# A recommender tower: y in two arrangements, ten feature slots, and tiles 3 to 8 copied in f32

## The edit

Layer 1 used 20 arrangements of the features (the last of them half empty) times one arrangement of y, the first 64 rows of layer 0's output written twice. Now there are ten slots of features and two arrangements of y, the second of them with neighbouring quarters swapped, so that ten slots times two give 20 chunks. The steps of layer 1 take each pair of slots once with either y. The second y is four more ScalarE activations of 32 rows per tile. Where the operand comes through PSUM (tile 0), one replication serves two steps. Each DMA run now moves the slots of a partition as one contiguous piece.

Tiles 3 to 8 have no split into bf16 parts and no replication. Their gathered rows are padded to 32 features per group, VectorE transposes them in f32 ("turned"), ScalarE's queue writes 39 rows twice to the scratch array, and all ten slots and the bent arrangement are loaded from there. Layer 0 of tile 3 now comes by DMA too, and the order of tile 2's sequence becomes that of tile 3: eight steps of layer 1, four of layer 0, two of layer 1.

```diff
-STRIDE = 11
-THIRDS = 3
-K0 = THIRDS * F
-C0, C1 = 7, 20
-COPIES = 5
-ROTATIONS = [0] + list(range(18, 0, -3)) + list(range(16, 0, -3)) + list(range(17, 0, -3)) + [C1 - 1]
-HALF_SLOT = C1 - 1
-assert sorted(ROTATIONS) == list(range(C1)) and set(ROTATIONS[:C0]) == set(range(0, 3 * C0, 3))
+DIRECT = 3
+QUARTER, SLOTS = 32, 10
+C0, C1 = 7, 2 * SLOTS
+COPY_ROWS, REPEATS = 2 * F, 2
 
 
 S0, S1 = (C0 + 1) // 2, C1 // 2
 
-RUNS = [(1, 4), (4, 7), (7, 10), (10, 13), (13, 16), (16, 19), (19, 20)]
+
+
+STEPS1 = [(0, 0), (1, 0), (0, 1), (1, 1), (2, 0), (2, 1), (3, 0), (3, 1), (4, 0), (4, 1)]
+assert sorted(STEPS1) == [(j, v) for j in range(SLOTS // 2) for v in range(2)]
+
+RUNS = [(1, 4), (4, 7), (7, 10)]
...
-PREPARE = {1: ((0, -1), (0, -1), (0, 1)), 2: ((1, 1), (1, 2), (1, 4)), 3: ((2, 0), (2, 1), (2, 2)),
-           4: ((2, 10), (2, 11), (2, 12)), 5: ((3, 8), (3, 9), (3, 11)), 6: ((4, 5), (4, 6), (4, 8))}
-PREPARE.update({k: ((k - 2, 3), (k - 2, 4), (k - 2, 6)) for k in range(7, NT)})
+PREPARE = {1: ((0, -1), (0, -1), (0, 1)), 2: ((1, 1), (1, 2), (1, 4)), 3: ((2, 4), None, None),
+           4: ((2, 10), None, None), 5: ((3, 9), None, None), 6: ((4, 6), None, None)}
+PREPARE.update({k: ((k - 2, 4), None, None) for k in range(7, NT)})
...
-def rotated(p, k):
-    return (p + STRIDE * k) % F
-
-
-def layer1_feature(p, slot):
-    return rotated(p % H1 if slot == HALF_SLOT else p, ROTATIONS[slot])
-
-
-def first_copy_row(slot):
-    r, c = ROTATIONS[slot] % THIRDS, ROTATIONS[slot] // THIRDS
-    return F + STRIDE * r - 6 * c
+def window(p):
+
+    return p % QUARTER + SLOTS * (p // QUARTER)
+
+
+def feature(p, slot):
+    return (window(p) + slot) % F
+
+
+def row_of_y(p, v):
+    return (p + QUARTER * v) % H1
...
 def bent(p):
-    return (p - STRIDE * (THIRDS - 1 - p // F)) % F
+
+    q = p // QUARTER
+    back = C0 * q if q < 3 else 0 if window(p) < F else C0 if window(p) < F + C0 + 3 else 2 * C0
+    return (window(p) - back) % F
+
+
+BENT_PIECES = [(0, QUARTER, 3), (96, 9, 1), (105, 10, 1), (115, 13, 1)]
...
+def slots_of(layer, i):
+    j = STEPS1[i][0] if layer else i
+    return [s for s in (2 * j, 2 * j + 1) if s < (SLOTS if layer else C0)]
+
+
+def steps_with(slot):
+    return [i for i in range(S1) if slot in slots_of(1, i)]
...
-    return LAST_ORDER if t == NT - 1 else LATE_ORDER if t == 3 else ORDER
+    return LAST_ORDER if t == NT - 1 else LATE_ORDER if t in (2, 3) else ORDER
...
-    return t == 0 or (t in (1, 2, 3) and layer == 0)
-
-
-def by_dma(t, j):
-
-    return t > 0 and not all(in_psum(t, 1, s // 2) for s in range(*RUNS[j]))
+    return t == 0 or (t in (1, 2) and layer == 0)
+
+
+def replicates(t, layer, i):
+
+    return in_psum(t, layer, i) and not (layer and STEPS1[i][1])
...
+        wide_rows = sb("wide_rows", [128, 2, 32 * D], f32)
+        turned = sb("turned", [128, COLS], f32)
...
-        rots = [sb(f"rots{k}", [128, 1 + C1, COLS], f32) for k in range(2)]
-        y2 = sb("y2", [128, 2, COLS], f32)
+        rots = [sb(f"rots{k}", [128, (1 + SLOTS) * COLS], f32) for k in range(2)]
+        y2 = sb("y2", [128, 2, 2, COLS], f32)
...
                 for j, (lo, hi) in enumerate(RUNS):
-                    if not by_dma(t, j):
-                        continue
                     if t >= 3:
 
-                        sp.wait_ge(z_made, number[(t - 2, 1, (hi - 1) // 2)] + 1)
-                    r = H1 if lo == HALF_SLOT else 128
-                    src = bass.AP(tensor=copies.tensor, offset=t * COPIES * F * COLS + first_copy_row(lo) * cols(t),
-                                  ap=[[cols(t), r], [6 * cols(t), hi - lo], [1, cols(t)]])
-                    sp.dma_start(rot(t, lo, hi)[0:r], src).then_inc(rots_in(t, j)[0], 16)
+                        sp.wait_ge(z_made, number[(t - 2, 1, steps_with(hi - 1)[-1])] + 1)
+                    if t >= DIRECT and j == 0:
+
+                        for p, n, q in BENT_PIECES:
+                            src = bass.AP(tensor=copies.tensor, offset=(t * COPY_ROWS + bent(p)) * cols(t),
+                                          ap=[[(SLOTS - C0) * cols(t), q], [cols(t), n], [1, cols(t)]])
+                            sp.dma_start(bent_of(t)[p:p + q * n, :], src).then_inc(rots_in(t, j)[0], 16)
+                        lo = 0
+                    w = (hi - lo) * cols(t)
+                    src = bass.AP(tensor=copies.tensor, offset=t * COPY_ROWS * COLS + lo * cols(t),
+                                  ap=[[SLOTS * cols(t), 128 // QUARTER], [cols(t), QUARTER], [1, w]])
+                    sp.dma_start(rot(t, lo, hi), src).then_inc(rots_in(t, j)[0], 16)
...
+        def last_use(n):
+
+            t, layer, i = order[n]
+            return number[(t, layer, steps_with(slots_of(layer, i)[0])[-1])] if layer else n
...
-                for c, s in enumerate(chunks(layer, i)):
+                for c, s in enumerate(slots_of(layer, i)):
                     last = nc.tensor.matmul(to[:, c, 0:cols(t)], sels[:, s, :], ep_of(t), start=True, stop=True)
...
-                    r = (H1 if s == HALF_SLOT else 128) if layer else K0
-                    weights = w1s[0:r, s, :] if layer else w0s[0:r, s, :]
-                    last = nc.tensor.matmul(acc(layer, t)[:, 0:cols(t)], weights, z[0:r, n % NZ, c, 0:cols(t)],
+                    weights = w1s[:, s, :] if layer else w0s[:, s, :]
+                    last = nc.tensor.matmul(acc(layer, t)[:, 0:cols(t)], weights, z[:, n % NZ, c, 0:cols(t)],
...
-                    if in_psum(t + 1 - layer, layer, i):
+                    if replicates(t + 1 - layer, layer, i):
                         replicate(n)
...
             def copy_features(t):
-                base = rots[t % 2][:, 1, 0:cols(t)]
+                base = rot(t, 0, 1)
                 act.wait_ge(base_made, t + 1)
-                act.dma_start(copy_rows(t, 0, K0), base[0:K0, :]).then_inc(copied[t % 2], 16)
-                act.dma_start(copy_rows(t, K0, COPIES * F - K0), base[0:COPIES * F - K0, :]).then_inc(copied[t % 2], 16)
+                for row, p, n in ((0, 0, 32), (32, 98, 30), (62, 45, 9)):
+                    act.dma_start(copy_rows(t, row, n), base[p:p + n, :]).then_inc(copied[t % 2], 16)
+
+            def copy_turned(t):
+                act.wait_ge(ep_made, t + 1)
+                for g in range(GROUPS):
+                    lo, hi = PER_GROUP * g, min(PER_GROUP * (g + 1), F)
+                    src = turned[32 * g:32 * g + hi - lo, :].unsqueeze(1).to_broadcast([hi - lo, REPEATS, COLS])
+                    to = bass.AP(tensor=copies.tensor, offset=(t * COPY_ROWS + lo) * COLS,
+                                 ap=[[COLS, hi - lo], [F * COLS, REPEATS], [1, COLS]])
+                    act.dma_start(to, src).then_inc(copied[t % 2], 16)
...
-                    nc.scalar.activation(y2[half, t % 2, 0:w], acc(0, t)[0:H1, 0:w], ACT.Relu, bias=bias0[0:H1, :])\
+                    nc.scalar.activation(y2[half, t % 2, 0, 0:w], acc(0, t)[0:H1, 0:w], ACT.Relu, bias=bias0[0:H1, :])\
                         .then_inc(y0_out, 1)
+                for q in range(4):
+                    to, by = slice(q * QUARTER, (q + 1) * QUARTER), slice((1 - q % 2) * QUARTER, (2 - q % 2) * QUARTER)
+                    nc.scalar.activation(y2[to, t % 2, 1, 0:w], acc(0, t)[by, 0:w], ACT.Relu, bias=bias0[by, :])\
+                        .then_inc(y0_swapped, 1)
...
-            prepare(3)
             layer1_out(1)
-            base_out(3)
-            copy_features(3)
+            copy_turned(3)
             for t in range(2, NT):
-                if t + 2 < NT:
-                    prepare(t + 2)
                 if t == MLP_T:
                     dense_in(0)
                     mlp_out(0)
                     mlp_out(1)
-                if 4 <= t < NT - 2:
-                    base_out(t + 2)
-                    copy_features(t + 2)
...
+                if layer and STEPS1[i] == (0, 1):
+
+                    dve.wait_ge(y0_swapped, 4 * (t + 1))
+                if in_psum(t, layer, i):
+                    made = step_of_operand(n)
+                    dve.wait_ge(rep_done, psum_rank[made] + 1)
+                    operand = slot(("step", made))[:, 0:w, 0:c]
                 else:
                     for j in runs_of(layer, i):
                         if (t, j) not in waited:
                             waited.add((t, j))
                             dve.wait_ge(*rots_in(t, j))
-                    operand = rot(t, 2 * i, 2 * i + w)[0:r, :, :]
+                    first_slot = slots_of(layer, i)[0]
+                    operand = rot(t, first_slot, first_slot + w).rearrange("p (k c) -> p k c", k=w)
                 if n >= NZ:
 
                     dve.wait_ge(w_done, n - NZ + 1)
-                factor = y2[:, t % 2, 0:c] if layer else bent_of(t)[0:r, :]
-                nc.vector.tensor_tensor(z[0:r, n % NZ, 0:w, 0:c], operand,
-                                        factor.unsqueeze(1).to_broadcast([r, w, c]), ALU.mult).then_inc(z_made, 1)
```

(159 more changed lines are left out.)

## The computation

```python
e = jnp.stack([tbl_f[ids[:, f]] for f in range(39)], axis=1)         # (2048, 39, 16)
def cin_layer(h, h0, W, b):
    z = jnp.einsum('bhd,bmd->bhmd', h, h0).reshape(B, -1, 16)
    return relu(jnp.einsum('oc,bcd->bod', W, z) + b[None, :, None])
y0 = cin_layer(e, e, W0, b0)                                          # 128 rows out
y1 = cin_layer(y0[:, :64], e, W1, b1)                                 # 64 * 39 products in
h = concat([sum_d(concat([y0[:, 64:], y1])), dense_ctx], axis=1)      # 208
out = relu(relu(h @ W_top1 + b_top1) @ W_top2 + b_top2) @ W_top3
```

## Baseline

| What | Before |
|---|---|
| median of 3 runs | 237.0 us |
| the profiled execution | 238.21 us, span of the slowest core 236.4 us |
| spans of the 8 cores | 229.9 to 236.4 us |
| TensorE (PE) busy | 217.7 us, 92% |
| VectorE (DVE) busy | 160.3 us, 68% |
| ScalarE (ACT) busy | 45.3 us, 19% |
| DMA traffic | 44.33 MB, 27,528 packets; mean 188 GB/s |

### Profiler output for the unedited kernel

The page is one execution under the profiler, slowest core; times in us unless marked ns, Lnnn a source line. Parts: engine busy times, 40 slices in busy tenths (PEclk is TensorE's granted clock), DMA queues, the critical chain, the costliest instruction groups (busy, mean ns, idle before and its releaser), DMA issues.

```text
span 236.4 us, 1924 instructions; the slowest of 8 cores (229.9 to 236.4 us)
## 1 busy us (share of the span) xinstructions
PE 217.7 (92%) x633; PEld 106.0 (45%) x633; DVE 160.3 (68%) x181; ACT 45.3 (19%) x85; POOL 94.5 (40%) x84
## 2 busy tenths in 40 slices
PE   0277779999999999999989999999999999999996
PEld 0035567756344434443434344434443663434444
DVE  4066647696787993877479999495969864199212
ACT  2011302404300610106113201310121210310011
POOL 2763737655474698867857982000000000000000
PEclk9997999999999999999999999999999999999999
DMA  5635269029998996993699599999948960000000
GB/s 109 190 79 158 36 144 281 7 71 236 318 346 218 293 375 173 305 362 91 153 280 378 152 274 318 331 163 317 369 150 237 387 197 0 0 0 3 0 0 0
DMA packets 27528, 44.33 MB, mean 188 GB/s; under 512 B 4004, under 2 KB 8729, under 8 KB 27518
## 3 DMA queue, kind: packets, MB, share of 16 engines
q1 hardware_dynamic: 22470, 40.18, 53.2%
q0 software_dynamic: 2560, 0.66, 5.2%
q10 hardware_dynamic: 2488, 3.37, 4.1%
HBM read 41.20 MB, written 3.00 MB: 187 GB/s over the span
## 4 chain that ended last, share of the span: by engine, by line
PE 81%; DMA 7%; DVE 4%; issue 3%; ACT 2%; ACTq 1%; another core or an unknown queue 1%; DVEq 0%
PE ps L431 70%; PE ps L417 4%; DMA selb<-sel_bent 3%; DMA rots<-copies 3%; DVE z L719 2%; PE ps L485 2%; DMA copies<-rots 1%; ACT y L600 1%; PE ps L469 1%; PE ps L453 1%; PE ps L502 1%; PE ps L407 1%; PE ps L408 1%; ACTq L653 1%
## 5 line engine op out<-in xcount | busy, mean ns | idle before, releaser
L431 PE MATMUL ps<-z,w1s 128*128 128x512 f32 (+3 forms) x360 | 145.1, 550 | 0.0
L379 POOL DMA_INDIRECT rows<-tables,idx x80 | 94.3, 1179 | 48.7 <-issue 20.2
L719 DVE TENSOR_TENSOR z<-rots,y 128x1024 f32<-128x1024 f32 (+1 forms) x80 | 87.7, 1150 | 22.4 <-ACT y L600 17.8
L431 PEld LDWEIGHTS ps<-z,w1s 128*128 128x128 f32 (+1 forms) x360 | 66.1, 190 | 71.0 <-issue 64.5
L431 PE MATMUL ps<-z,w0s 117*128 117x512 f32 (+1 forms) x126 | 53.1, 560 | 0.6 <-DVE z L719 0.6
L431 PEld LDWEIGHTS ps<-z,w0s 117*128 117x128 f32 x126 | 24.0, 197 | 23.4 <-issue 21.0
L719 DVE TENSOR_TENSOR z<-rots 117x1024 f32<-117x1024 f32 (+1 forms) x20 | 20.9, 1084 | 12.9 <-issue 7.0
L600 ACT ACTIVATE y<-ps,bias 64x512 f32<-64x512 f32 (+1 forms) x18 | 11.4, 634 | 56.9 <-PE ps L431 56.2
L719 DVE TENSOR_TENSOR z<-ps,rots 117x512 f32<-117x512 f32 (+2 forms) x16 | 13.2, 855 | 11.1 <-PE ps L417 5.5
L417 PE MATMUL ps<-ep,sels 128*128 128x256 bf16 (+1 forms) x48 | 11.2, 311 | 5.5 <-DVE z L719 4.2
L485 PE MATMUL ps<-top1b 128*128 128x512 bf16 x13 | 4.5, 504 | 10.2 <-DMA selb<-sel_bent 10.2
(11 more groups left out here) (52 smaller groups left out, 51.8 us busy)
## 6 DMA issues: line engine op xcount, KB each, us to landing
rots<-copies SPq DMA_DIRECT2D x42, 768.0 KB, 12.8
rots<-copies SPq DMA_DIRECT2D x6, 384.0 KB
copies<-rots ACTq DMA_DIRECT2D x7, 234.0 KB
rows<-tables,idx POOLq DMA_INDIRECT x80
copies<-rots ACTq DMA_DIRECT2D x7, 156.0 KB
w1s<-w_all SPq DMA_DIRECT2D x1, 896.0 KB
rots<-copies SPq DMA_DIRECT2D x7, 128.0 KB
top<-wt SPq DMA_DIRECT2D x1, 512.0 KB
```

The source lines that it names most:

```text
L379: pool.indirect_dma_start(rows[:, t, j * D:(j + 1) * D], None, tables, bass.IndirectOffsetOnAxis(ap=idx[:, at:at + 1], axis=0))\
L431: last = nc.tensor.matmul(acc(layer, t)[:, 0:cols(t)], weights, z[0:r, n % NZ, c, 0:cols(t)], start=first_step and c == 0, stop=final and ...
L719: nc.vector.tensor_tensor(z[0:r, n % NZ, 0:w, 0:c], operand, factor.unsqueeze(1).to_broadcast([r, w, c]), ALU.mult).then_inc(z_made, 1)
```

## Expected

TensorE was taken to bound the kernel. From 237.0 us, 5.2 for bf16 replication and 1.0 for waits on VectorE came off and a 1.5 us stall was added: 232.3 us, range 229 to 236.5.

## Measured

New time over old: 1.277, so slower.

The changed kernel takes 304.07 us (median of 10 runs, 301.28 to 314.58) against 237.23 us for the kernel before (10 runs). The ratio is 1.277, with a 95% interval of 1.272 to 1.283: it is 67 us slower, where 232.3 us was forecast. All eight cores take longer alike, with spans of 292.0 to 301.6 us. In some executions of any of these kernels the cores of one die take some per cent longer, and the ratios given here leave those executions out.

The account below looks back on a forecast made before the run.

Parts of the forecast that it names:

- The step that failed: DMA loads: counted among the rest with slack, carrying half the loads per tile, after a share of 0.95 from 60 to 75 us.
- The weak point: Layer 0 of tile 3, now loaded by DMA: one stall of about 1.5 us expected, with a 1.91 us VectorE sum behind it.
- The stated way to end slower: Tile 3's load takes 12.8 us after a 4 us write; TensorE starves some 8 us: 239 us; slower had chance 0.11.
- The cover: Between tile 3's transpose and first use: eight minus five tile 2 steps plus VectorE's lead, some 8 to 10 us of TensorE.
- The saving on TensorE: bf16 replication matmuls removed, 19 wide at 0.21 us and ten narrow at 0.12 us: 5.2 us less.
- the slack that was claimed: Swapped y: four more activations of about 0.68 us, some 4 us behind layer 0, needed only by the third step.

## Looking back

### Why the prediction was wrong

**The main cause: each load of feature slots runs on 4 of the 16 DMA engines.** In the changed kernel a load's outermost dimension is 4 (quarters of 32 partitions), and it moves some 90 to 110 GB/s at a DMA share of 0.3. A tile's 2.6 MB then take about 25 us, and TensorE waits 63.9 us for its operands. With the same loads cut into one per quarter, so that the outermost dimension counts 32 rows, and bytes, rows and pieces unchanged, the kernel took 242.6 us instead of 304.1, so 61 of the 67 us hang on this. With two quarters per load (outermost 2) it took 456.4 us at 53 GB/s. With the outermost 4 kept but the pieces cut back to 2 KB it stayed at 299.8 us. The Trainium skill states the rule, in "DMA: Bandwidth & Descriptors", section "Why a DMA increments its semaphore by 16 and not by 1": the number of engines is the largest number up to 16 that divides the size of the slowest dimension on both sides. By that rule 128 partitions against 4 quarters give 4 engines, 64 against 2 give 2, and 32 against 32 give 16. The traces agree, with DMA shares of 0.27 to 0.32, 0.13 and about 1.0.

**The step that failed** gave DMA slack: it "carries half the loads per tile", where its share had been 0.95 before. The bytes did fall, from 44.33 to 26.65 MB, but the rate was assumed to stay. The diff showed the outermost dimension on the HBM side changing from 128 rows to 4 quarters, and that was not read. Here the DMA's rate hung on the access pattern (53, 105 and 204 GB/s at an outermost 2, 4 and 32), and the pattern was part of the change.

**The weak point was named in the right place and made far too small.** A single stall of about 1.5 us was expected ahead of layer 0 of tile 3. In the changed kernel that stall is 17.0 us, and more like it follow at the next tiles (63.9 us in 16 waits), since each transpose waits behind the loads of the tile before. The stated way to end slower, a late load that costs some 8 us in all and gives 239 us, is close to the kernel with one load per quarter (one stall of 10.2 us, 242.6 us), but it did not foresee the 304 us, because it took the old landing time as its worst case.

**The stall that stays with all engines in use was mis-sized too.** In the kernel with one load per quarter it was 10.2 us against 1.5 forecast. The cover was right: 8 to 10 us of TensorE's work were expected behind tile 3's transpose, and TensorE went on for 9.4 us (61.14 to 70.5 us). The chain was not: from the transpose to the first product took 18.2 us (61.14 to 79.34 us), of which waiting for the first loads takes 9.9. The forecast also left out the clock behind such a stall, an estimated 3 us. Starting the chain four steps earlier in that kernel took the waits at the products from 10.4 to 7.1 us in the mean of the cores, and the kernel from 1.7% above the kernel before to 0.8% below (interval 1.6% below to level), or from 1.4% to 0.6% above by the medians of all runs. So the late start is worth 2 to 6 us, and some of the stall stays.

**The saving on TensorE may well be there, but no run isolated it.** 5.2 us of bf16 replication were to go. In the kernel with one load per quarter PE is busy 212.5 us against 217.7 before, a difference of 5.2 us, though its busy time also holds the estimated 3 us of lower clock. A sum of the times gives 239.4 (before, same chip) - 5.2 + 10.2 = 244.4, less about 2 us of shorter waits at the replications (4.2 before, 2.2 now), so 242.4 against 242.6 measured. With the 3 us of clock it would be 245.4, so part of this agreement is luck. The sum also mixes cores and proves nothing.

**The second arrangement of y had nearly the slack that was claimed.** Its four extra activations per tile (19.0 us of ScalarE in all for the wide tiles) held VectorE up for 2.4 us in the changed kernel. For the wide tiles none of them stands on the chain that ended last; in the narrow tiles, near 34 us, three of them do, at about 0.47 us each, which the forecast had not counted. In the kernel with one load per quarter VectorE waits 0.4 us for those of tile 2, on core 3, ahead of tile 3's transpose, and so on the chain into the stall.

### What to carry to other kernels

A DMA's cost is not its bytes alone: when a diff rewrites the access pattern of a load, read its outermost dimension on both sides before its size. Here a count of 4 instead of 128 made the kernel 67 us slower while the bytes fell by 40%, and 61 of them came back when the count was 32. Read a long DMA wait together with the DMA share. In the changed kernel the share beside the wait was 0.3, and the cause was few engines per load; in the kernel with one load per quarter it was near 1, so all engines were already in use. And when a load is moved onto the critical path, add up its whole chain from the first producer (here transpose, store, issue, load: 18 us) against the work that lies between (9.4 us).

### What the runs showed of the hardware that was not expected

All 16 engines busy did not mean full rate. In the kernel with one load per quarter, so loads of 32 partitions each, the share was 0.97 to 1.01 at 204 to 206 GB/s, that is about 13 GB/s per engine, where the changed kernel's loads over 128 partitions with 4 engines ran at an estimated 26 per engine (105 / 4), and the kernel before had 296 GB/s at a share of 0.95. The Trainium skill, "SBUF — State Buffer", section "Door 1: The DMA port swizzle", says that 32 partitions reach only 8 of the 16 ports of SBUF, for at most about 218 GB/s. The measured 204 to 206 GB/s lie just below that. From 141 to 150 us, where loads of the dense network and stores mix in, the same kernel moved 223 GB/s at a share of 1.02. No run here separated the ports from another cause, such as the shared source rows.

The queue held up the engine that issues into it. In the kernel with two quarters per load, one issue of a slot load took 490 ns at the least, 3,354 in the median and 19,099 at the most, as this row of its issue line on the SyncE queue shows (ns min/median/max):

```profile
L394 SPq DMA_DIRECT2D rots<-copies x48: 490/3354/19099, 29.1 to 397.4; - x48
```

With one load per quarter the same line needed 418 ns in the median and 740 at the most. A queue that drains slowly also delays the issue of what stands behind it: one load of the dense network's weights, issued behind them at 294.18 us, took 8.27 us to issue.
